# Self attention of a decoder layer: one round of eight score maps per step, or two rounds side by side on the array

### What is the reference?

```python
q = (x @ Wq).reshape(b, t, 32, 16).transpose(0, 2, 1, 3) * 16 ** -0.5   # 32 half heads of 16 channels
k = (x @ Wk).reshape(b, t, 32, 16).transpose(0, 2, 1, 3)
v = (x @ Wv).reshape(b, t, 16, 32).transpose(0, 2, 1, 3)                # 16 heads of 32 channels
aw = softmax(einsum('bhqd,bhkd->bhqk', q, k) + causal, axis=-1)
aw = aw.reshape(b, 16, 2, t, t)
aw = aw[:, :, 0] - lam * aw[:, :, 1]
attn = einsum('bhqk,bhkd->bhqd', aw, v)
attn = attn * rsqrt(mean(attn * attn, axis=-1) + 1e-05) * (1.0 - LAMBDA_INIT)
x = x + attn.transpose(0, 2, 1, 3).reshape(b, t, 512) @ Wo
```

### What was edited?

`self_part` now counts pairs of rounds. Pair w holds the rounds e = 2w and o = 2w + 1, and a block has two pairs, an even and an odd one. The order of every engine is written anew:

```diff
-    for m in range(-16, 4 * NB + 6):
...
+    for w in range(-9, 2 * NB + 3):
+        b, odd = divmod(w, 2)
+        e, o = 2 * w, 2 * w + 1
+        late = b - 2 == NB - 1
+        do("scores", w)
+        if odd:
+            do("load_x", b + 5)
+            do("turn_x", b + 4)
+            do("copy_x", b + 4)
+            do("low_xt", b + 4)
+        else:
             do("turn_o", b - 2)
             do("copy_o", b - 2)
+            do("low_ot", b - 2)
+        do("tops", e)
+        do("tops", o)
+        do("values", o - 2)
+        do("scaled", o - 2)
+        if odd:
+            do("v", b + 1)
+            do("wo", b - 2, 0)
+        else:
             do("q", b + 2)
+            do("k", b + 2, 0)
+            if late:
+                do("wo", b - 2, 0)
+        do("exps", e)
+        do("exps", o)
+        do("weigh", e)
+        if not odd:
+            do("evict_q", b + 2)
+        do("turned", e)
+        do("weigh", o)
+        do("copy_aw", e)
+        if odd:
+            do("wo", b - 2, 1)
             do("evict_v", b + 1)
+            do("norm_o", b - 1)
+        else:
+            do("k", b + 2, 1)
+            if late:
+                do("wo", b - 2, 1)
+            do("other_q", b + 2)
+            do("norm_x", b + 4)
+            do("evict_k", b + 2)
             do("square", b - 1)
             do("mean_square", b - 1)
             do("rms", b - 1)
+        do("values", e)
+        do("scaled", e)
...
+        do("turned", o)
+        do("copy_aw", o)
+        if odd or late:
+            do("add_x", b - 2)
+            do("store_x", b - 2)
+        if odd:
+            do("stats", b + 5)
...
```

`scores` issues both rounds at once, on all four row groups, into the banks 1 to 4. It waits for the exponentials of both rounds of the pair before, and counts one up when the first two banks are done and one when the last two are:

```diff
-                    pe.wait_ge(S["a_e"], m - 1)
+                    pe.wait_ge(S["a_e"], m)
                 for j in range(4):
-                    for r in range(2):
+                    for r in range(4):
...
                 for i in range(2):
                     for hf in range(2):
-                        for r in range(2):
-                            q, j, ct = (qB if hf else qA), 2 * (u % 2) + r, 2 * (u // 2) + i
+                        for j in range(4):
+                            q, ct = (qB if hf else qA), 2 * odd + i
                             col = i * 256 + hf * 128
-                            e = pe.matmul(bank(bk + r, col, col + 128), q[32 * j:32 * j + 32, d, ct, :],
+                            e = pe.matmul(bank(1 + j, col, col + 128), q[32 * j:32 * j + 32, d, ct, :],
                                           kT[32 * j:32 * j + 32, d, ct, :], start=False,
                                           stop=i == 1 and hf == 1, skip_group_check=True)
-                e.then_inc(S["p_s"], 1)
+                            if i == 1 and hf == 1 and j % 2 == 1:
+                                e.then_inc(S["p_s"], 1)
```

More of the change, by code:

```diff
@@ L72, in self_part @@
             do("copy_o", b - 2)
-            do("q", b + 2)
[L74 to L83, removed]
-            do("evict_v", b + 1)
[L85 to L102, removed]
+            do("low_ot", b - 2)
+        do("tops", e)
+        do("tops", o)
@@ L103, in self_part @@
             do("square", b - 1)
-            do("stats", b + 4)
-        if u == 2:
-            do("evict_k", b + 2)
             do("mean_square", b - 1)
             do("rms", b - 1)
[L109 to L112, removed]
+        do("values", e)
+        do("scaled", e)
+        if e >= 4 * NB + 6 - AHEAD:
             for n in range(2):
-                cross_round(do_cross, 2 * (m - (4 * NB + 6)) + n)
+                cross_round(do_cross, 2 * (e - (4 * NB + 6)) + n)
@@ L117, in cross_part @@
+        do("turned", o)
[5 more added lines that the diff above has]
+            do("stats", b + 5)
+        if o >= 4 * NB + 6 - AHEAD:
+            for n in range(2):
+                cross_round(do_cross, 2 * (o - (4 * NB + 6)) + n)
 def cross_part(do):
@@ L527, in three, with scores @@
                 return pe.matmul(out_, lh(1), rh(0), start=False, stop=last)
[L529 to L532, removed]
+            def scores(w):
+                b, odd = divmod(w, 2)
+                d, m = b % 4, 2 * w
+                if not odd:
                     pe.wait_ge(S["a_qA"], 2 * (b // 2) + 2)
@@ L538, in scores @@
                 if m >= 2:
-                    pe.wait_ge(S["a_e"], m - 1)
+                    pe.wait_ge(S["a_e"], m)
                 for j in range(4):
-                    for r in range(2):
+                    for r in range(4):
                         at = slice(32 * r, 32 * r + 32)
-                        pe.matmul(ps[32 * j:32 * j + 32, 512 * (bk + r):512 * (bk + r) + 512], idb[at, at],
+                        pe.matmul(ps[32 * j:32 * j + 32, 512 * (1 + r):512 * (1 + r) + 512], idb[at, at],
                                   mkb[at, j, :].unsqueeze(1).broadcast_to([32, 4, 128]), start=True, stop=False,
@@ L559, in turn_x, with project @@
                 turn(lambda c: xn[:, 128 * c:128 * c + 128], 0).then_inc(S["p_xT"], 1)
-            def project(bk, w, n):
+            def project(bk, w, n, parts):
                 p2, h = divmod(n, 2)
-                for i in range(2):
+                for i in parts:
                     for c in range(4):
@@ L579, in q, with k @@
                     pe.wait_ge(S["a_vA"], n - 1)
-                project(5, 0, n).then_inc(S["p_q"], 1)
-            def k(n):
+                project(5, 0, n, (0, 1)).then_inc(S["p_q"], 1)
+            def k(n, half):
+                if half:
+                    project(6, 1, n, (1,)).then_inc(S["p_k"], 1)
+                    return
                 if n < 2:
@@ L588, in k @@
                     pe.wait_ge(S["v_x1"], n - 4)
-                project(6, 1, n).then_inc(S["p_k"], 1)
+                project(6, 1, n, (0,))
             def v(b):
@@ L632, in turn_o, with wo, self_step @@
                 turn(lambda c: on[:, 128 * c:128 * c + 128], 0).then_inc(S["p_oT"], 1)
[L634 to L642, removed]
+            def wo(b, half):
+                if half == 0:
+                    pe.wait_ge(S["l_oo"], b + 1)
+                    if b + 4 < NB:
+                        pe.wait_ge(S["v_kT"], b + 5)
+                    else:
+                        pe.wait_ge(S["v_x1"], b)
+                    if b == 0:
+                        pe.wait_ge(S["v_ws"], 6)
+                for c in (2 * half, 2 * half + 1):
                     e = three(bank(6), lambda p: oTL[:, c, :] if p else OTH[:, c, :], lambda p: WBL[:, 1, c, :] if p else WH[:, 1, c, :],
                               c == 0, c == 3)
-                e.then_inc(S["p_wo"], 1)
-            def self_step(name, n):
+                if half:
+                    e.then_inc(S["p_wo"], 1)
+            def self_step(name, n, *at):
                 if name in ("scores", "turned", "values"):
-                    if 0 <= n < 4 * NB:
+                    if 0 <= n < (2 * NB if name == "scores" else 4 * NB):
                         {"scores": scores, "turned": turned, "values": values}[name](n)
                 elif name in ("turn_x", "q", "k", "v", "turn_o", "wo") and 0 <= n < NB:
-                    {"turn_x": turn_x, "q": q, "k": k, "v": v, "turn_o": turn_o, "wo": wo}[name](n)
+                    {"turn_x": turn_x, "q": q, "k": k, "v": v, "turn_o": turn_o, "wo": wo}[name](n, *at)
             def top(n):
@@ L950, in self_step @@
                         {"exps": exps, "copy_aw": copy_aw}[name](n)
-                elif name in ("copy_x", "evict_q", "evict_v", "square", "copy_o", "low_xt", "low_ot") and 0 <= n < NB:
+                elif name in ("copy_x", "other_q", "evict_v", "square", "copy_o", "low_xt", "low_ot") and 0 <= n < NB:
                     if name == "square" and n == 2:
                         split_w()
-                    {"copy_x": copy_x, "low_xt": low_xt, "low_ot": low_ot, "evict_q": evict_q, "evict_v": evict_v, "square": square, "copy_o": copy_o}[name](n)
+                    {"copy_x": copy_x, "low_xt": low_xt, "low_ot": low_ot, "other_q": evict_q, "evict_v": evict_v, "square": square, "copy_o": copy_o}[name](n)
                     if name == "low_xt" and n == 1:
                         begin_qk()
-                    if name == "evict_q" and n == 0:
+                    if name == "other_q" and n == 0:
                         begin_a()
```

### Where does the old version spend its time?

One profiled execution on the slowest core, in us unless ns is written; L12 is line 12 of the kernel. 1 busy time (PEld: TensorE's weight loads), 2 busy tenths in 40 slices (PEclk: granted clock), 3 DMA queues, 4 the chain that ended last, 5 costly groups with the idle time before them and its releaser, 6 DMA issues.

```text
span 3919.9 us, 74126 instructions
## 1 busy us (share of the span) xinstructions
PE 3775.1 (96%) x24778; PEld 2974.5 (76%) x24778; DVE 2853.0 (73%) x5969; ACT 2340.5 (60%) x5418; POOL 1806.4 (46%) x2121
## 2 busy tenths in 40 slices
PE   7999999979999999999889999999999999999999
PEld 6888888844444444444389999999999999999998
DVE  5777777657888888888746777777777777877333
ACT  5777777647777777776725555555555555555221
POOL 2222223233555555554424556665666665665210
PEclk9999999979999999999999999999999999999999
DMA  5000000023443333444236999999999999998421
GB/s 203 20 26 23 23 23 23 18 79 109 126 124 121 122 123 122 128 133 143 85 102 197 270 260 267 268 267 264 259 268 267 265 267 267 268 267 235 157 94 60
DMA packets 290168, 621.37 MB, mean 159 GB/s; under 512 B 70000, under 2 KB 78576, under 8 KB 289664
## 3 DMA queue, kind: packets, MB, share of 16 engines
q1 hardware_dynamic: 224640, 464.01, 36.3%
q0 software_dynamic: 64000, 150.52, 15.9%
q10 hardware_dynamic: 1152, 2.10, 0.1%
HBM read 459.93 MB, written 155.98 MB: 157 GB/s over the span
## 4 chain that ended last, share of the span: by engine, by line
PE 85%; DVE 7%; ACT 4%; issue 3%; DMA 1%; SPq 1%; POOL 0%; DVEq 0%; ACTq 0%; POOLq 0%
PE ps L525 20%; PE ps L527 18%; PE ps L526 18%; PE ps L701 6%; PE ps L512 4%; PE ps L662 4%; PE ps L684 4%; PE ps L551 3%; PE ps L624 3%; PE ps L795 2%; PE ps L821 2%; ACT PX L973 2%; DVE WD L1454 1%; DVE NM L1306 1%; PE ps L543 1%
## 5 line engine op out<-in xcount | busy, mean ns | idle before, releaser
L525 PE MATMUL ps<-WG,XT 128*128 128x352 f32 x2304 | 765.4, 332 | 8.0 <-DVE XT L1483 5.4
L526 PE MATMUL ps<-WG,XT 128*128 128x352 f32 x2304 | 744.0, 323 | 0.0
L527 PE MATMUL ps<-WG,XT 128*128 128x352 f32 x2304 | 743.9, 323 | 0.0
L973 ACT ACTIVATE PX<-ps 128x1024 f32<-128x1024 f32 x512 | 523.4, 1022 | 261.1 <-PE ps L684 253.7
L1306 DVE TENSOR_REDUCE NM<-ps 128x2 f32<-128x1024 f32 x512 | 622.5, 1218 | 69.3 <-PE ps L662 65.9
L1800 POOL DMA_INDIRECT sum<-YO,TI x224 | 399.2, 1782 | 495.8 <-issue 392.0
L1447 DVE TENSOR_TENSOR WG<-WL,WG 128x704 fp32r<-128x704 f32 x528 | 450.2, 883 | 30.9 <-ACT WG L1086 30.7
L1119 ACT ACTIVATE HS<-ps 128x352 f32<-128x352 f32 x288 | 133.9, 465 | 559.5 <-PE ps L527 559.5
L1489 DVE TENSOR_TENSOR HS<-ps,HS 128x352 f32<-128x352 f32 x288 | 151.0, 524 | 423.6 <-ACT HS L1119 420.1
L525 PEld LDWEIGHTS ps<-WG,XT 128*128 128x128 f32 x2304 | 433.9, 188 | 9.1 <-DVE XT L1483 6.3
L906 ACT ACTIVATE PA<-ps,nb 128x128 f32<-128x128 f32 x1024 | 360.4, 381 | 131.7 <-DVE nb L1175 131.6
(11 more groups left out here) (275 smaller groups left out, 8677.5 us busy)
## 6 DMA issues: line engine op xcount, KB each, us to landing
WL<-in_w_gate SPq DMA_DIRECT2D x128, 704.0 KB, 4.3
WL<-in_w_up SPq DMA_DIRECT2D x128, 704.0 KB, 5.9
DL<-in_w_down SPq DMA_DIRECT2D x128, 512.0 KB, 8.4
kq_parts<-HL SPq DMA_DIRECT2D x64, 512.0 KB, 3.0
KS<-kq_parts SPq DMA_DIRECT2D x384, 64.0 KB
QS<-kq_parts SPq DMA_DIRECT2D x384, 64.0 KB
DL<-in_w_down SPq DMA_DIRECT2D x128, 192.0 KB, 9.1
CB<-sum POOLq DMA_DIRECT2D x64, 256.0 KB, 3.0
```

Source lines behind the costliest of these rows:

```text
L525: pe.matmul(out_, lh(0), rh(0), start=first, stop=False)
L526: pe.matmul(out_, lh(0), rh(1), start=False, stop=False)
L527: return pe.matmul(out_, lh(1), rh(0), start=False, stop=last)
L973: act.activation(PX[:, n % 4, :, :], ps[:, 5 * 512:7 * 512], ACT.Exp, scale=0.25).then_inc(S["a_px"], 1)
```

### What were the times without the change?

| what | us |
| --- | --- |
| time, median of three runs | 3923.88 |
| the profiled execution, its own time | 3921.74 |
| its span, first to last instruction | 3919.9 |
| scores of the first round begin, of the last round | 39.2, 803.4 |
| TensorE busy, share of the span | 3775.1, 96% |
| VectorE busy | 2853.0, 73% |
| ScalarE busy | 2340.5, 60% |
| GpSimd busy | 1806.4, 46% |
| mean granted clock of TensorE | 0.987 of full speed |

### What happened to the run time?

The edit saved 0.78% of the run time.

The changed kernel takes 3895.89 us (median of four runs, 3889.58 to 3899.40) where the kernel before takes 3925.21 beside it: a ratio of 0.9922, interval 0.9907 to 0.9937, 29.3 us less. The profiled execution took 3892.88 us, 28.9 less than the one before.

What follows compares the result with a forecast made beforehand. TensorE's instructions bound the self attention (11.95 us a pair); afterwards a dependence chain would, at 11.25. Gains of 35.0, 5.6 and 1.4, together 42.0, from 3921.7 gave 3879.7, stated as 3880 us, range 3850 to 3912.

Steps and rivals of the forecast that it cites:

- The scores: Self attention on TensorE: four row groups overlap fully, so a pair's scores cost 1.47 us in place of 2.86.
- partial overlap: Rival for the scores: four groups overlap halfway, 0.44 us more, a loop of 11.69 us, 3906 us in all; 15%.
- two at a time: Rival for the scores: only two row groups overlap, 0.88 us more, a loop of 12.13 us, 3933 in all; 5%.
- The chain: Self attention pair: scores, turn, copy, low, two exponentials, weigh(o), turned(o), next masks; 11.25 us, above TensorE's 10.56.
- Were low hidden: Rival, shorter chain: without the low part on ScalarE the maxima set the loop, 10.98 us, 3864 in all; 10%.
- The sum: Whole kernel: gains of 35.0, 5.6 and 1.4 us, together 42.0, off the profiled 3921.7 us.
- The regular stretch: Fifty pairs of the self attention, each 11.25 us in place of 11.95: 35.0 us gained.
- The first pairs: First eight pairs of the self attention, with waits for weights: 5.6 us gained, bounds 0 and 8.9.
- The last four pairs and what follows: Self attention's last four pairs, lacking q and k, already waiting for the chain: no gain, 5 us either way.
- The other stages only begin earlier: Stages behind the self attention: they keep their lengths, so nothing gained or lost there.
- What I costed at nothing: VectorE's queued work, evictions, GpSimd's low, rms and stats, and loads and stores: all covered, adding 0 to the loop.
- rival (c): Clock falls after TensorE's new wait, scores 1.2 us longer: a loop of 12.45 us, 3952 in all; 10%.

Runs made afterwards that it cites:

- e2: Changed kernel, order untouched, with score matmuls on two row groups at a time instead of four: 3924.56 us, 0.9996 of the kernel before.
- e3: Changed kernel with 0.70 us of unneeded matmuls per pair put just ahead of TensorE's wait for the even round's weights: 3887.95 us, 0.9894.
- e5: Changed kernel with the splitting (low_xt, low_ot) moved to the pair's last step, behind copy_aw of the odd round: 3872.31 us, 0.9859.
- e8: Changed kernel with q and k also run in the last two blocks, on old data, results unread: 3883.48 us, 0.9892.
- after_again: The changed kernel run once more, unedited: 3890.96 us, 0.9911 of the kernel before.
- e7: Changed kernel: odd round's turned and copy_aw behind next scores, splitting last, VectorE's evict_k, mean_square, add_x, stats behind next maxima: 3896.46 us, 0.9924.
- e10: e7 plus e8's extra q and k, odd round's turned behind q or v, its copy_aw between the two sets of exponentials: 3850.67 us, 0.9810.
- e1: Changed kernel with the splitting (low_xt, low_ot) moved behind the pair's exponentials and copy_aw of the even round: 3930.67 us, 0.9999.

### Why the prediction held, and where its sizes were off

**The scores** cost 1.47 us a pair, as worked out. Four groups overlap as fully as two do. Of the rivals, partial overlap and two at a time are excluded by the eights every 0.22 us, and e2 shows that the overlap carries the gain. The Trainium skill's factor of 3.07 for four row tiles (TensorE: Matmul & The Clock Gate, "Measured speedup vs the span model") would have meant, in the prediction's estimate, a loop of 11.5; the trace has 11.28, so in this stream the factor does not apply. That the same estimate's time, about 3896, is the measured median is luck: it rests on a longer loop than the trace has and on the same sum, which was too large.

**The chain** came out at 11.28 for 11.25, with every link within 0.03 us. e3 shows that TensorE had room, e5 that low was the link that could be spared and what it cost, 0.27 us. Were low hidden, I had said, the maxima would set the loop, at 10.98; in e5 it was 11.02.

**The sum** was too large, 42.0 for 28.9, in four terms. *The regular stretch*, 35.0, was 30.0: the 11.95 that I took per pair is the mean over the stretch, and it holds a longer pair at its beginning, where other weights are split. Without that pair it was 11.92 before and is 11.28 now, 0.64 and not 0.70, 49 times: 31.5 in all. The longer pair itself, 14.80 us against 13.36 for its two rounds before, lost 1.4; I had put it at the 0.70 of the others. That is not the change's alone: with the same steps this pair took 12.18 us in e8 and 15.36 in after_again, and where it took over 14 us the clock fell in it (below). *The first pairs*, 5.6, gave 3.9, inside their bounds. *The last four pairs and what follows*, "nothing, 5 either way", lost some 3 us, 82.9 before and 85.9 now: pairs 60 to 62 still gained 0.5, and from pair 63 on 3.5 were lost. TensorE waits 4.97 us for VectorE in pair 62, ahead of 756.43; the clock stood at 0.50 from 755.9 to 793.4 us; and ahead of the cross attention's first scores TensorE waits for their input from DMA, where it did not before:

```profile
809.95 0.79 PE L683 MATMUL ps<-KS,QS 48*128 48x512 f32 x4 [3.48 <-DMA QS<-kq_parts]
```

What each of these costs no run takes apart; e7 and e10 have no such wait for DMA, and pair 63 and what follows take 44.0 and 47.9 us in them, 49.0 here. *"The other stages only begin earlier"* failed by 3.2 us in the cross attention; it took 1234 to 1240 us in the runs of this study, and why stays open. By the clock's rows in the traces it spent 41.0 us at 0.50 before and 54.6 after the change (71.7 in e5, which has the 1240), which would fit the clock as the cause; no run tests it.

**What I costed at nothing** held in the regular stretch, but one of the reasons given for it was not enough. GpSimd's subtractions were "needed half a block later", which is right for their readers and says nothing of whom they meet on the way. In the changed kernel they fall beside the maxima or right behind them, and the maxima keep their time. e1 moved them back by some 6 us and lost the whole gain.

**The clock** kept 1.00 in 49 of the stretch's 50 pairs, with a gap of 0.65 to 0.81 us in each, and rival (c) is excluded for these. In the first pair, the longer one, it came true once. TensorE waits 2.70 us there, and behind the wait the clock stood at 0.50 for 3.4 us, from 144.9 on; the pair's mean is 0.88:

```profile
144.19 0.66 PE L526 MATMUL ps<-CST,aw 128*128 128x128 f32 x4 [2.70 <-DVE aw L1230]
134.24:149.04 14.80, 12.10 (x125) 11.38 (x125) 12.62 (x31) 9.10 (x38) 2.48 (x6) 0.88 0.12 38
```

In after_again (a gap of 2.70) and e3 (1.99) it fell at this place too; in e8 the gap was 1.55, the clock kept 1.00 and the pair took 12.18 us. At the stage's end it fell at 755.9 us, in the course of a wait of 4.97 us:

```profile
756.43 1.12 PE L526 MATMUL ps<-CST,aw 128*128 128x128 f32 x4 [4.97 <-DVE aw L1230]
```

### What carries over to other kernels?

When the engine that sets the time is made faster, write out the chain of the next bound from the latencies in the trace before choosing the order: here the same four-group scores give nothing, 0.8% or 1.4% (e1, the changed kernel, e5) by where one small step stands, and 1.9% with more of the order changed (e10). Behind a single buffer, two users need a whole turnaround between them, and a step that is moved off one engine's path takes its followers on the other engines with it: look at what these will run beside. A mean over a stretch is not the length of its regular step.

### What did the runs show of the hardware?

- The joining operations of weigh on VectorE, which read two tensors in SBUF, and GpSimd's subtraction of two tensors in SBUF are in each other's way: four took 2.15 us in place of 1.14, and the subtraction 1.42 in place of 1.29 (e1). Three of the four keep their 0.35 us; the fourth, which begins behind the subtraction (414.17), takes 1.36 and ends 0.15 us behind it. The row maxima, which read PSUM, are not in its way: in the changed kernel the second lies from 411.67 to 412.90 beside a subtraction from 412.06 to 413.35 and takes the 1.23 of the first (1.22); the small operation on SBUF behind it, which reads one tensor, takes 0.46 us in place of 0.17. The Trainium skill has the rule (SBUF — State Buffer, "Who interferes with whom"): an instruction of VectorE with two SBUF inputs contends with one of GpSimd that reads SBUF, and whichever comes second is blocked. The trace agrees for weigh, in the order, as the operation that came second waited, and in the size: the added 1.01 us is less than one subtraction, 1.42. Why the small operation with its one tensor is held too, no run shows. The fourth operation of weigh in e1, then the timeline of the changed kernel behind the turn:

```profile
414.38 1.36 DVE L1232 SCALAR_TENSOR_TENSOR aw<-PA,CC 128x128 f32<-128x128 f32 x1
```

```profile
411.39 0.17 DVE L1196 TENSOR_SCALAR nb<-nm 128x8 f32<-128x8 f32 x1
411.67 1.23 DVE L1192 TENSOR_REDUCE nm<-ps 128x8 f32<-128x1024 f32 x1
412.06 1.29 POOL L1700 TENSOR_TENSOR oTL<-oT,OTH 128x512 fp32r<-128x512 f32 x1 [0.72 <-ACT OTH L903]
412.93 0.46 DVE L1196 TENSOR_SCALAR nb<-nm 128x8 f32<-128x8 f32 x1
```
- Score matmuls on two and on four row groups step at the same 0.22 us, so a second pair of groups is free; and one set's last passes overlap the first ones of the next set, which has the two other row groups (e2, 2.02 us for 1.47 + 0.88 expected).
